# The scratch writes of Q and K move behind half 1's gather and maxima in SyncE's step

### Which function is being tuned?

```python
def _attention(x, W_q, W_k, W_v, W_o):
    q, k, v = split(x @ W_q.T), split(x @ W_k.T), split(x @ W_v.T)
    attn = softmax(scale * einsum('bnqd,bnkd->bnqk', q, k), axis=-1)
    o = einsum('bnqk,bnkd->bnqd', attn, v)
    return o.transpose(0, 2, 1, 3).reshape(b, l, dm) @ W_o.T

x = x + a_alpha * _attention(_ada_rmsnorm(x, t, gamma, beta), W_q, W_k, W_v, W_o)
x = x + f_alpha * _swiglu(_ada_rmsnorm(x, t, gamma2, beta2), gate_w, hidden_w, out_w, out_b)
out = (layernorm(x) * weight + bias + tanh(cond @ lin_w.T + lin_b)) * weight + bias
```

### Which lines change?

In step i SyncE wrote Q and K of batch i+3 to the scratch as the last thing of the step, and then began step i+1 with the gather of half 1 of batch i+2 and the maxima of half 1 of batch i+1. Now the same write (of batch i+2, one step number on) stands in the following step, behind that gather and those maxima and ahead of the loads of `alpha`, x and weights and of the gather of half 0. No transfer is added or dropped, and no other engine's program changes.

```diff
                 if has(i):
                     load_maxima(1, i, p)
+                if has(i + 2):
+
+                    if has(i):
+                        for half in range(HALVES):
+                            wait_dma(sp, qk_in[half], i, p, GATHERS)
+                            apart(sp)
+                    spread(0, qn, q_split, q_out, i + 2, p)
+                    spread(1, kn, k_split, k_out, i + 2, p)
                 if isinstance(i, int) and i == 0:
 ...
                 if has(i + 1):
                     load_maxima(0, i + 1, q)
-                if has(i + 3):
-
-                    if has(i + 1):
-                        for half in range(HALVES):
-                            wait_dma(sp, qk_in[half], i + 1, q, GATHERS)
-                            apart(sp)
-                    spread(0, qn, q_split, q_out, i + 3, q)
-                    spread(1, kn, k_split, k_out, i + 3, q)
```

### Where does the old version spend its time?

One profiled execution on the slowest core, in us unless ns is written; L12 is line 12 of the kernel. 1 busy time (PEld: TensorE's weight loads), 2 busy tenths in 40 slices (PEclk: granted clock), 3 DMA queues, 4 the chain that ended last, 5 costly groups with the idle time before them and its releaser, 6 DMA issues.

```text
span 639.9 us, 14806 instructions
## 1 busy us (share of the span) xinstructions
PE 590.7 (92%) x5494; PEld 510.1 (80%) x5494; DVE 436.3 (68%) x775; ACT 334.7 (52%) x720; POOL 299.3 (47%) x371
## 2 busy tenths in 40 slices
PE   4677899999999998999998899999999999999994
PEld 4565677777777666777666799999999999999993
DVE  7465677777778676777772356766676777667664
ACT  2315666776676666676665244444444444444431
POOL 7222133432443342343220256777666666776653
PEclk9768989999999999999999899999999999999998
DMA  6927566677676668576602001111111100111110
GB/s 160 293 86 220 162 208 191 191 215 230 179 218 206 175 191 235 167 213 189 145 13 68 1 2 43 43 41 41 41 41 41 35 22 25 41 41 41 42 42 34
DMA packets 40556, 73.12 MB, mean 114 GB/s; under 512 B 5544, under 2 KB 18472, under 8 KB 40520
## 3 DMA queue, kind: packets, MB, share of 16 engines
q1 hardware_dynamic: 40520, 72.64, 39.0%
HBM read 42.60 MB, written 29.43 MB: 113 GB/s over the span
## 4 chain that ended last, share of the span: by engine, by line
PE 69%; SPq 10%; DMA 7%; DVE 4%; issue 4%; ACT 3%; POOL 1%; DVEq 0%; POOLq 0%; ACTq 0%
PE g L780 17%; PE mx L780 14%; PE st L780 14%; PE pv L780 7%; DMA qs<-nmt 7%; PE pv L996 5%; PE st L980 5%; SPq L277 4%; SPq L292 4%; PE mx L940 3%; DVE kn L663 1%; ACT kn L564 1%; DVE neg_max L650 1%; PE g L809 1%; PE g L888 1%
## 5 line engine op out<-in xcount | busy, mean ns | idle before, releaser
L650 DVE TENSOR_REDUCE neg_max<-mx 128x4 f32<-128x1024 f32 x128 | 156.6, 1223 | 68.4 <-PE mx L940 68.1
L508 ACT ACTIVATE prob<-st 128x1024 f32<-128x1024 f32 x128 | 131.2, 1025 | 98.0 <-PE st L980 94.6
L442 POOL TENSOR_TENSOR qs<-prob,qs 128x256 fp32r<-128x256 f32 x128 | 101.4, 793 | 81.5 <-ACT qs L580 79.7
L780 PE MATMUL st<-xn,w_ffn 128*128 128x256 f32 x768 | 100.9, 281 | 0.0
L780 PE MATMUL mx<-xn,w_ffn 128*128 128x256 f32 x768 | 100.6, 281 | 0.0
L780 PEld LDWEIGHTS mx<-xn,w_ffn 128*128 128x128 f32 x768 | 94.6, 190 | 0.4 <-issue 0.4
L780 PEld LDWEIGHTS st<-xn,w_ffn 128*128 128x128 f32 x768 | 93.8, 188 | 0.0
L980 PE MATMUL st<-qs,ks 64*128 64x256 f32 x512 | 65.1, 333 | 17.5 <-DMA qs<-nmt 14.8
L780 PE MATMUL g<-xn,w_attn 128*128 128x256 f32 x384 | 67.1, 320 | 6.7 <-POOL xn L390 6.7
L980 PEld LDWEIGHTS st<-qs,ks 64*128 64x128 f32 x512 | 38.6, 186 | 42.9 <-DMA qs<-nmt 18.2
L780 PE MATMUL pv<-w_ffn,qs 128*128 128x256 f32 x384 | 66.0, 280 | 4.0 <-POOL qs L442 3.9
(11 more groups left out here) (86 smaller groups left out, 867.3 us busy)
## 6 DMA issues: line engine op xcount, KB each, us to landing
qs<-qk_scratch SPq DMA_DIRECT2D x64, 192.0 KB, 4.2
ks<-qk_scratch SPq DMA_DIRECT2D x64, 192.0 KB, 5.0
qk_scratch<-qn SPq DMA_DIRECT2D x16, 512.0 KB, 2.8
qk_scratch<-kn SPq DMA_DIRECT2D x16, 512.0 KB, 2.8
crow<-cond_rows SPq DMA_DIRECT2D x16, 384.0 KB, 3.6
x_sb<-in_x SPq DMA_DIRECT2D x16, 256.0 KB, 3.9
qk_scratch<-qn SPq DMA_DIRECT2D x16, 256.0 KB, 3.0
qk_scratch<-kn SPq DMA_DIRECT2D x16, 256.0 KB, 3.5
```

Source lines behind the costliest of these rows:

```text
L442: gp.tensor_tensor(h_lo[:, j, :], h_full[:, j, :], plain(h_hi[:, j, :]), ALU.subtract).then_inc(hl_done[j], 1)
L508: sc.activation(prob[:, k:k + 2, :, :].rearrange("p k t q -> p (k t q)"), st[:].rearrange("p e n -> p (e n)"), ACT.Exp, scale=SCALE).then_ ...
L650: ve.reduce_max(neg_max[:, u // HS, :, u % HS, :], mx[:].rearrange("p e (t k) -> p e t k", t=TT), AX.X, negate=True).then_inc(max_done[u], 1)
L780: op = te.matmul(out, lhs(l, k), rhs(r, k), start=start and k == 0 and n == 0, stop=stop and k == tiles - 1 and n == 2)
```

### How long did it take before?

| | |
|---|---|
| time, median of 3 runs | 644.56 us (639.16 to 645.88) |
| the profiled execution | 641.76 us, span 639.9 us |
| TensorE busy over the span | 590.7 us (92%) |
| VectorE, ScalarE, GpSimd busy | 436.3, 334.7, 299.3 us |
| DMA traffic over the span | 73.12 MB |
| 180 to 200 us (phase 1): TensorE busy, DMA share, rate | 19.47 of 20 us, 0.65, 194 GB/s |
| 340 to 640 us (phase 2): TensorE busy, DMA share, rate | 286.50 of 300 us, 0.12, 36 GB/s |
| granted clock of TensorE from 100 to 340 us | 1.00 of full speed |
| one step of phase 1, from the wait at u = 4 that ended at 175.14 us to the one that ended at 193.86 us | 18.72 us |

### Did it help?

The kernel now needs 2.2% more time.

The changed kernel takes 657.48 us (median of 4 runs, 654.4 to 658.23) against 645.22 us before (639.16 to 646.31): ratio 1.0219, 95% interval 1.0175 to 1.0263, so it is slower by about 2%. The profiled execution took 658.04 us, with a span of 656.2 us.

The account below looks back on a forecast made before the run. The prediction took TensorE as all but saturated in phase 1, with phase 2 untouched. A gain of up to about 12 us less 4 us lost on half 0 gave 8 us, so 638 us, range 629 to 649.

Parts of the forecast that it names:

- the price on half 0: Start of each step: later scratch writes delay half 0's gather and maxima; a third of the gain lost, 4 us.
- The gain: Phase 1, u = 4: half 1's maxima arrive earlier, removing most of TensorE's wait there; up to about 12 us.
- TensorE's only regular idle: Phase 1, u = 4: the second pass of scores waits for half 1's maxima, 14.8 us over 13 waits.
- the earlier gather: Half 1's gather no longer waits for the K write's issue, so its maxima are issued 0.4 us earlier.
- the bytes that no longer stand ahead of half 1's maxima: DMA queue: 1.5 MB of scratch writes no longer precede these maxima, which land an estimated 0.3 to 0.8 us earlier.
- 1.5 us of slack: Next step's first scores: room for half 0's maxima to go later, should the writes' landing take 1 to 2 us more.
- The way to the slower side: Writes land 3 us later, TensorE idles 1.5 us or more at each u = 0; about 651 us; slower by over 1%: 0.20.

### Why was the prediction wrong: the price on half 0?

The change made the kernel slower, 657.48 us against 645.22, because it pushed half 0's gather and maxima past the moment at which TensorE needs them. A step of attention has eight slots u; the scores of half 0 begin at u = 0 and those of half 1 at u = 4. There the scores of the current batch need the half's row maxima (16 KB, put into rows of the stack of Q by DMA), and a first pass for the next batch's maxima needs the half's gather (Q and K read back from the scratch in HBM). The writes of Q and K, 1.5 MB a step, are ready before half 1's maxima are, but now stand in SyncE's order behind the wait for those maxima. Then the writes, 0.5 MB of loads of x and weights and half 0's gather go into the DMA queue in one go, and half 0's maxima, behind all of these, come too late for u = 0 of the next step; in four of the ten late steps between 40 and 340 us half 0's gather of K came later still. With only the two loads taken out of that place and put ahead of half 1's maxima, the kernel took 629.91 us; with only the wait for half 1's maxima gone, 628.46 us; with the writes put ahead of that wait again and half 1's gather left first, 629.29 us.

- **The gain was forecast about rightly, at 12 us.** The prediction said that TensorE's only regular idle, 14.8 us at u = 4 where it waits for half 1's maxima, would nearly vanish, worth up to 12 us. After the change no such wait was left between 40 and 340 us, and a step without a stall lasted 18.36 us, against 18.72 us for the step before with its wait of 0.53 us. With the writes where the change has them and the two loads taken out from behind them, the kernel came to 629.91 us against 643.53 us before, a gain of about 14 us. How it divides between the earlier gather and the bytes that no longer stand ahead of half 1's maxima, which the prediction put at 0.4 and 0.3 to 0.8 us a step, was not measured apart. With the writes put ahead of half 1's maxima again, but behind half 1's gather, the kernel was as fast (629.29 us), which speaks for the gather.
- **The step that failed is the price, set at 4 us; the runs put it at about 28 us (657.48 - 629.91).** The prediction reckoned that half 0's maxima would be issued at most 1 to 2 us later and had 1.5 us of slack, so a third of the gain was lost. In the step read from the trace they went 10.2 us after half 1's maxima became ready, where the trace before has 8.8 us (197.02 - 188.25). So the issue was 1.4 us later, within what was reckoned, though for another reason: the writes' issue took 2.5 us instead of the reckoned 1.9, and the issue of alpha (a row of factors), x, weights and half 0's gather of Q, which follows them, was left out of the sum. That used up the slack. What the prediction put at nothing is a longer way of the maxima themselves: they took 7.06 us from first issue to TensorE's matmul, 1.9 us longer than the 5.16 us of half 1's maxima before, by which the slack of 1.5 us comes out. The load of x, in the same stretch of the queue, took 6.2 us to land (median) against 3.9 before.
- **It is the bytes that go into the queue ahead, more than the issue.** With two transfers of 16 KB in all left where the loads stood, so that half 0's maxima went as late as in the changed kernel (10.1 us after half 1's), the kernel took 633.09 us; without these issues, 629.91. The issue is worth about 3 us, the backlog about 24 of the 28 us between 657.48 and 629.91. With the load of x left there and only the weight load taken out it took 639.23 us, although half 0's maxima went no later in its step (9.45 us after half 1's) than with both loads out (9.6 us). The page "DMA: Bandwidth & Descriptors" of the Trainium skill states in its section "Queues, rings and completion order" that each DMA engine takes the descriptors of a ring in the order of the ring. The trace agrees in so far as 16 KB of maxima, issued behind 2.9 MB of other transfers that had gone out in the 7 us before, took 7.06 us. Across the whole queue there was no such order: half 0's gather of K, issued ahead of these maxima, landed at 190.22 us, and TensorE had the maxima at 188.81.
- **The way to the slower side was named at the right place, with the wrong mechanism.** The prediction gave 651 us for the case that the back-to-back writes take 3 us longer to land and half 0's gather waits for them. The writes of K landed in 4.0 and 3.9 us (medians) against 2.8 and 3.5 before, and SyncE waited for them only 4.3 us in all between 40 and 340 us. What was late was what stood behind them.
- **A wait at one place is not worth what it was at another.** TensorE's waits for DMA came to 15.4 us against 14.8 before, yet the span grew by 16.3 us. In the step read from the trace two waits fell together, 1.98 and 0.94 us with 0.5 us of matmuls between them, and TensorE's granted clock was 0.50 (1.2 GHz) from 190 to 196 us; that step took 24.42 us instead of 18.36, of which 2.92 us are the waits and about 3 us, by an estimate, 6 us at half the clock. In this execution slower matmuls make up 12.9 of the 16.3 us. How this share falls out in other executions stays open: one of the changed kernel had a mean clock of 0.972, about that of the profile before (0.971), and a span of 656.5 us all the same.

### What carries over to other kernels?

Before a transfer is moved behind a wait, add up when each later transfer of that queue is issued and how many bytes stand ahead of it, and compare this with the moment at which its consumer needs it; an idle stretch of the DMA engines followed by a full one is the sign that a wait at the head of the order is bunching the traffic. Small transfers that gate the busiest engine should not stand behind bulk loads that nobody needs soon: bulk loads go into the stretch in which the queue's engine waits anyway. Here that, or putting the writes between the gather and the maxima, turns a loss of 2% into a gain of 2%.

### What did the runs show of the hardware that was not expected?

Moving 0.5 MB of loads a step by about 10 us within the same queue, with no change in the amount of work, made 28 us of difference over 16 batches, more than all of TensorE's waits for DMA between 40 and 340 us in the slower kernel (15.4 us). Between the two profiled executions (spans of 656.2 and 627.1 us) TensorE's idle time makes up 14.9 of the 29.1 us, and slower matmuls, with the clock that fell after some of the waits, the other 14.2 us. While the DMA engines were full the rate was not the same in every stretch: 378 GB/s from 176 to 178 us, in the writes (share 0.99), and 202 GB/s from 186 to 188 us, mostly in the gathers (share 1.02).
